# Centred output weights, a fused norm and residual, and one ScalarE table set in a transformer block's tail

## What was changed

- Setup: the output weights are scaled as before and then lose their mean over the output features, so the projected rows have mean zero; the sum of the routing token is also kept.
- Norm and residual: instead of normalising `ao` on VectorE and adding on GpSimd, VectorE does `x = ao * r + x` in one instruction per tile for three rows of each half; GpSimd does a multiply and an add for rows 1 and 5.
- `xr`: made by ScalarE (Identity with scale and bias, one instruction per tile) instead of by VectorE; the routing products are taken from `x`, and mean and scale are put in afterwards on 16 columns.
- ScalarE's order: row 4's copy goes ahead of the first roots, the second half's roots ahead of the first gelus; `xr` rows are made between gelus and beside the groups of the loop.
- Tables: the set `natural_log_exp_and_others`, for Ln and Exp, is loaded explicitly.
- Rebases: the Ln ahead of the first three rebases is replaced by the exponent bits of the sum (a shift and a fused multiply-add on VectorE); the mantissa goes on as the start of the next group. Only the last group still has a Ln.

```diff
+                nc.scalar.preload_act_table_set(LOG_EXP)
                 input_roots(act, 0)
...
-                nc.vector.tensor_scalar(w_o[:, :, :], w_o[:, :, :], o_scale[:, 0:1], None, ALU.mult)
+                link(nc.vector.tensor_scalar(w_o[:, :, :], w_o[:, :, :], o_scale[:, 0:1], None, ALU.mult))
+                link(nc.vector.tensor_reduce(w_o_mean[:, :], w_o[:, :, :], AX.X, ALU.add))
+                link(nc.vector.tensor_scalar(w_o_mean[:, :], w_o_mean[:, :], 1.0 / D, None, ALU.mult))
+                nc.vector.tensor_tensor(w_o[:, :, :], w_o[:, :, :], w_o_mean[:, :, None].to_broadcast([P, 2, P]),
+                                        ALU.subtract)
+                link(nc.vector.tensor_reduce(route_sum[:, :], route_row[:, :], AX.X, ALU.add))
+                link(nc.vector.tensor_scalar(route_sum[:, :], route_sum[:, :], -1.0, None, ALU.mult))
...
+        ADDED_BY_POOL = (1, 5)
...
-                for b in range(B):
-                    pool.wait_ge(s_an, b + 1)
+                for k, b in enumerate(ADDED_BY_POOL):
+                    pool.wait_ge(s_rn, b // HALF_ROWS + 1)
                     row = slice(b * QB, (b + 1) * QB)
+                    nc.gpsimd.tensor_tensor(ao[:, row, :], ao[:, row, :],
+                                            vr[:, 0, row, None].to_broadcast([P, QB, D]), ALU.mult).then_inc(s_x2, 1)
+                    pool.wait_ge(s_x2, 2 * k + 1)
                     nc.gpsimd.tensor_tensor(x[:, row, :], x[:, row, :], ao[:, row, :], ALU.add).then_inc(s_x2, 1)
...
+                def xr_rows(b):
+
+                    act.wait_ge(s_xs, b // HALF_ROWS + 1)
+                    for i in range(b * QB, (b + 1) * QB):
+                        ins = nc.scalar.activation(xr[:, i, :], x[:, i, :], ACT.Identity,
+                                                   scale=vt[:, 0, i:i + 1], bias=shift[:, i:i + 1])
+                    ins.then_inc(s_xr, 1)
...
+                out_rows(HALF_ROWS)
                 layer_norm(0, 0)
-                for b in half(1):
+                for b in half(1)[1:]:
                     out_rows(b)
                 layer_norm(1, 0)
                 layer_norm(0, 1)
+                xr_rows(0)
+                xr_rows(1)
                 xr_copy(0)
+                layer_norm(1, 1)
                 gelus(0)
+                xr_rows(2)
                 gelus(1)
-                layer_norm(1, 1)
+                nc.scalar.preload_act_table_set(LOG_EXP)
+                xr_rows(3)
...
-                act.wait_ge(s_ra, 1)
-                nc.scalar.activation(ts[:, :], zsum[:, :], ACT.Ln).then_inc(s_ra, 1)
                 done = 2
                 for r in range(REBASES):
-                    act.wait_ge(s_r, 2 + 2 * r)
+                    act.wait_ge(s_r, 2 + r)
                     nc.scalar.activation(f[:, :], z[:, :], ACT.Exp).then_inc(s_ra, 1)
                     for b in range(done, min(done + GELUS_BESIDE[r], B)):
+                        xr_rows(b + 2)
                         gelus(b)
                     done += GELUS_BESIDE[r]
-                    act.wait_ge(s_r, 3 + 2 * r)
-                    n = GROUP_STEPS[r]
-                    nc.scalar.activation(ts[:, :], tt[:, n:n + 1], ACT.Ln,
-                                         scale=float(K_ROUTE ** -n * 2.0 ** -T_SHIFT)).then_inc(s_ra, 1)
-                act.wait_ge(s_r, 2 + 2 * REBASES)
+                    nc.scalar.preload_act_table_set(LOG_EXP)
...
-                        pe.wait_ge(s_u, 1)
+                        pe.wait_ge(s_u, 2)
...
-                def attention_norm(h):
+                def attention_added(h):
+
                     dve.wait_ge(s_rsq[0], h + 1)
                     s = tiles(h)
                     newton(dve, link, vr[:, 0, s], vg[:, 0, s], vt[:, 0, s])
-                    normed(ao, ao, half(h), lambda i: vr[:, 0, i:i + 1], s_an)
+                    dve.sem_inc(s_rn, 1)
+                    for b in half(h):
+                        if b not in ADDED_BY_POOL:
+                            for i in range(b * QB, (b + 1) * QB):
+                                ins = nc.vector.scalar_tensor_tensor(out=x[:, i, :], in0=ao[:, i, :],
+                                                                     scalar=vr[:, 0, i:i + 1], in1=x[:, i, :],
+                                                                     op0=ALU.mult, op1=ALU.add)
+                    link(ins)
...
+                def routing_dots(h):
+
+                    for i in range(HT * h, HT * (h + 1)):
+                        ins = nc.vector.tensor_tensor_reduce(out=ao[:, i, :], in0=x[:, i, :], in1=route_row[:, :],
+                                                             scale=1.0, scalar=0.0, op0=ALU.mult, op1=ALU.add,
+                                                             accum_out=dots[:, i:i + 1])
+                    link(ins)
+                    s = tiles(h)
+                    link(nc.vector.scalar_tensor_tensor(out=dots[:, s], in0=mv[:, s, 0], scalar=route_sum[:, 0:1],
+                                                        in1=dots[:, s], op0=ALU.mult, op1=ALU.add))
...
-                    normed(xr, x, half(h), lambda i: vt[:, 0, i:i + 1], s_xr)
...
                 attention_stats(0)
-                attention_norm(0)
+                attention_added(0)
                 input_stats(0)
                 attention_stats(1)
-                input_norm(0)
-                attention_norm(1)
-                routing_scores(0)
+                routing_dots(0)
+                input_scales(0)
+                attention_added(1)
                 input_stats(1)
-                input_norm(1)
-                routing_scores(1)
+                routing_dots(1)
+                input_scales(1)
...
+                def rebase(total):
+
+                    link(nc.vector.tensor_scalar(expo[:, :], total.bitcast(I32), 23, None, ALU.logical_shift_right))
+                    link(nc.vector.scalar_tensor_tensor(out=beta[:, :], in0=expo[:, :], scalar=LN2, in1=beta[:, :],
+                                                        op0=ALU.mult, op1=ALU.add))
+
+                def mantissa(total):
+
+                    link(nc.vector.tensor_scalar(tt[:, 0:1].bitcast(I32), total.bitcast(I32), MANTISSA, UNIT,
+                                                 ALU.bitwise_and, ALU.bitwise_or))
+
+                link(nc.vector.tensor_scalar(beta[:, :], zmax[:, :], -(EXP_BIAS + K_BITS) * LN2, None, ALU.add))
+                dve.wait_ge(s_ra, 1)
+                total = zsum[:, 0:1]
                 for r in range(REBASES):
 
+                    rebase(total)
                     nc.vector.tensor_scalar(z[:, :], u[:, :], beta[:, 0:1], CLIP, ALU.subtract, ALU.min)\
                       .then_inc(s_r, 1)
-                    link(nc.vector.memset(tt[:, 0:1], 1.0))
+                    mantissa(total)
```

More of the change, by code:

```diff
@@ L8 @@
 U32 = mybir.dt.uint32
+I32 = mybir.dt.int32
 ALU = mybir.AluOpType
@@ L33 @@
 K_ROUTE = 8.0
+T_SHIFT = 16
 REBASE = 13
-T_SHIFT = 16
+K_BITS = 3
+EXP_BIAS = 127
+MANTISSA = 0x007FFFFF
+UNIT = 0x3F800000
 CLIP = 60.0
@@ L45 @@
 LN2 = 0.6931471805599453
-LOG_K = 2.0794415416798357
 LOG_SHIFT = 32
+LOG_EXP = "natural_log_exp_and_others"
 class Chain:
@@ L89, in program @@
         o_scale = sb("o_scale", [P, 1])
+        w_o_mean = sb("w_o_mean", [P, 2])
         lam_in = sb("lam_in", [P, 4, H * DH])
@@ L94, in program @@
         route_row = sb("route_row", [P, D])
+        route_sum = sb("route_sum", [P, 1])
         w1 = sb("w1", [P, LIGHT + HEAVY])
@@ L978, in program @@
         s_rsq = [sem(f"s_rsq{k}") for k in range(3)]
-        s_an = sem("s_an")
+        s_rn = sem("s_rn")
         s_x2 = sem("s_x2")
+        s_xs = sem("s_xs")
+        ADDED_BY_POOL = (1, 5)
         s_u = sem("s_u")
@@ L1019, in program @@
             u_col = tmp("u_col", [P, QB, B])
+            dots = tmp("dots", [P, TILES])
+            shift = tmp("shift", [P, TILES])
             xr_t = tmp("xr_t", [P, 2, N])
@@ L1034, in program @@
             beta = tmp("beta", [B, 1])
+            expo = tmp("expo", [B, 1], I32)
             ts = tmp("ts", [B, 1])
@@ L1163, in _ @@
                 layer_norm(0, 1)
+                xr_rows(0)
+                xr_rows(1)
                 xr_copy(0)
+                layer_norm(1, 1)
                 gelus(0)
+                xr_rows(2)
                 gelus(1)
-                layer_norm(1, 1)
+                nc.scalar.preload_act_table_set(LOG_EXP)
+                xr_rows(3)
                 act.wait_ge(s_r, 1)
                 nc.scalar.activation(e[:, :], z[:, :], ACT.Exp, accum_out=zsum[:, :]).then_inc(s_ra, 1)
-                act.wait_ge(s_ra, 1)
-                nc.scalar.activation(ts[:, :], zsum[:, :], ACT.Ln).then_inc(s_ra, 1)
                 done = 2
                 for r in range(REBASES):
-                    act.wait_ge(s_r, 2 + 2 * r)
+                    act.wait_ge(s_r, 2 + r)
```

(80 more changed lines are left out.)

## The computation

```python
def layernorm(x): return (x - mean(x)) / sqrt(var(x) + 1e-5)

x = x + layernorm(O @ W_o.T)                 # O: 256 features of the heads
y = layernorm(x)
xr = y / max(norm(y), 1e-12) * 128 ** 0.5    # gammas are folded into w1
light = gelu(xr @ w1_l + b1_l) @ w2_l + b2_l
heavy = gelu(xr @ w1_h + b1_h) @ w2_h + b2_h
s = y @ routing_token
b = -relu(s)
for _ in range(50):                          # eps = 0.1, k = 8
    a = eps * log(k) - eps * logsumexp((s + b) / eps)
    b = -relu(s + a)
scores = exp((s + a + b) / eps); top_k(scores, 128)
x = x + layernorm(light + heavy on the 128 chosen tokens of each row)
```

## The kernel as it stood

| | |
|---|---|
| median of 3 runs | 885.75 us |
| the profiled execution's own time | 884.21 us |
| its span in the trace | 882.4 us |
| TensorE matmul busy | 702.9 us (80%) |
| VectorE busy | 692.6 us (78%) |
| ScalarE busy | 543.7 us (62%) |
| GpSimd busy | 399.4 us (45%) |
| mean granted TensorE clock | 0.89 of full speed |

### Profiler output for the unedited kernel

One profiled execution on the slowest core, in us unless ns is written; L12 is line 12 of the kernel. 1 busy time (PEld: TensorE's weight loads), 2 busy tenths in 40 slices (PEclk: granted clock), 3 DMA queues, 4 the chain that ended last, 5 costly groups with the idle time before them and its releaser, 6 DMA issues. The chain is left out here.

```text
span 882.4 us, 24386 instructions
## 1 busy us (share of the span) xinstructions
PE 702.9 (80%) x7456; PEld 415.7 (47%) x7456; DVE 692.6 (78%) x1787; ACT 543.7 (62%) x1009; POOL 399.4 (45%) x975
## 2 busy tenths in 40 slices
PE   1867399999989989998998998999987756498910
PEld 1434265555545544554554554555542752366700
DVE  6674587889878877886986896889861589688997
ACT  1654126777757776775775775777776455477514
POOL 4464224556545554553653554555546322001143
PEclk9998658999989998997997997999989788699955
DMA  4799941221221221221221222122000000000003
GB/s 125 272 405 408 377 99 42 67 62 51 68 69 45 60 54 45 66 67 34 58 66 46 58 58 64 45 67 53 21 2 2 1 1 0 1 1 0 2 0 95
DMA packets 67658, 67.38 MB, mean 76 GB/s; under 512 B 10017, under 2 KB 58210, under 8 KB 67554
## 3 DMA queue, kind: packets, MB, share of 16 engines
q1 hardware_dynamic: 67554, 65.90, 23.8%
HBM read 33.23 MB, written 31.72 MB: 74 GB/s over the span
## 5 line engine op out<-in xcount | busy, mean ns | idle before, releaser
L906 DVE TENSOR_REDUCE nmax<-psum 128x1 f32<-128x512 f32 (+3 forms) x768 | 408.9, 593 | 79.8 <-PE psum L750 78.8
L877 ACT ACTIVATE probs<-psum 128x512 f32<-128x512 f32 x640 | 347.9, 597 | 156.7 <-PE psum L778 155.0
L683 POOL TENSOR_SCALAR_AFFINE_SELECT probs<-probs 128x256 f32<-128x256 f32 (+1 forms) x448 | 188.1, 440 | 220.3 <-ACT probs L877 220.1
L746 PE MATMUL psum<-k_st,q_st 48*128 48x512 bf16 (+3 forms) x1024 | 267.3, 319 | 15.4 <-DVE psum L956 13.8
L778 PE MATMUL psum<-q_st,k_st 51*128 51x512 bf16 (+3 forms) x1024 | 220.0, 311 | 22.4 <-issue 16.6
L748 PE MATMUL psum<-diag_r,diag_l 64*128 64x128 bf16 x1024 | 209.8, 227 | 0.0
L750 PE MATMUL psum<-diag_r,diag_l 64*128 64x64 bf16 x1024 | 187.2, 195 | 0.0
L795 PE MATMUL psum<-probs,v_aug 128*17 128x512 f32 (+3 forms) x2048 | 171.8, 456 | 1.2 <-POOL probs L683 1.2
L750 PEld LDWEIGHTS psum<-diag_r,diag_l 64*128 64x128 bf16 x1024 | 102.8, 101 | 42.8 <-issue 7.6
L778 PEld LDWEIGHTS psum<-q_st,k_st 51*128 51x128 bf16 x1024 | 70.0, 96 | 91.2 <-ACT probs L877 41.8
L748 PEld LDWEIGHTS psum<-diag_r,diag_l 64*128 64x128 bf16 x1024 | 100.4, 98 | 7.7 <-issue 1.1
(11 more groups left out here) (159 smaller groups left out, 875.0 us busy)
## 6 DMA issues: line engine op xcount, KB each, us to landing
q_st<-q_scratch SPq DMA_DIRECT2D x128, 96.0 KB, 2.3
k_st<-k_scratch SPq DMA_DIRECT2D x128, 96.0 KB, 2.4
q_scratch<-probs SPq DMA_DIRECT2D x16, 384.0 KB, 4.3
k_scratch<-probs SPq DMA_DIRECT2D x16, 384.0 KB, 4.1
v_scratch<-v_out SPq DMA_DIRECT2D x8, 544.0 KB, 5.5
v_aug<-v_scratch SPq DMA_DIRECT2D x64, 68.0 KB, 1.9
q_scratch<-probs SPq DMA_DIRECT2D x16, 256.0 KB, 4.3
k_scratch<-probs SPq DMA_DIRECT2D x16, 256.0 KB, 4.1
```

What stands on the lines that cost most here:

```text
L683: ins = nc.gpsimd.affine_select(out=v, in_=v, compare_op=ALU.is_ge, fill=0.0, base=0, pattern=[[0, v.shape[1]], [1, P]], channel_multiplie ...
L746: nc.tensor.matmul(bank[:, a * w:(a + 1) * w], q_st[r0:r0 + KR, s, qb * P:w], k_st[r0:r0 + KR, s, 0:w], start=True, stop=False)
L877: nc.scalar.activation(probs[:, p % 2, g, j % 2], psum[:, exp_bank(p, j), :], ACT.Exp, scale=SCALE).then_inc(s_prob, 1)
L906: nc.vector.tensor_reduce(nmax[:, p % 2, qb, combos[0]:combos[-1] + 1:2], bank[:, 0:len(combos) * w].rearrange("p (a n) -> p a n", n=w), A ...
```

## On the chip

Change in run time: -0.63%.

The changed kernel takes 879.84 us (median of 16 runs, 877.52 to 882.45) against 885.8 us (16 runs, 882.15 to 887.78): a ratio of 0.9937, 95% interval 0.9922 to 0.9952, or some 5.6 us less by that ratio. Its profiled execution took 881.82 us, one of its slower ones, with a span of 880.1 us, so the two spans differ by only 2.3 us.

| stage (us) | before | after | difference |
|---|---|---|---|
| start to attention's first VectorE instruction | 103.92 | 110.88 | +6.96 |
| attention, to VectorE's first instruction in the last block | 583.15 | 584.73 | +1.58 |
| from there to ScalarE's first copy of projected rows | 8.56 | 7.56 | -1.00 |
| from there to GpSimd's first multiply by the routing weights | 149.07 | 138.70 | -10.37 |
| from there to the end | 37.70 | 38.23 | +0.53 |

A forecast was written before the change was run, and what follows sets the result against it. The gain was to come from the tail, a chain carried by VectorE through layer norms, routing loop and top-k: 7 + 1.7 + 1.8 - 0.5 = 10 us less, giving 876 us, range 871 to 881.

The forecast's parts named there:

- Attention fills the first 690 us ... I expect nothing there: Attention stage: its matmuls, reductions and exponentials are untouched, so no change in time was expected there.
- The added VectorE work on the weights: Setup: the extra weight work was claimed to fall where VectorE already idles.
- The fused pass: Last block, VectorE: 12 fused tiles per half replace normalising; 3.2 us plus some 2.5 us of GpSimd's work, 5.7 per half.
- TensorE will not use all of that ... 7 us earlier, not 14: Last block: scores ready about 14 us earlier, but TensorE's order and ScalarE's rows leave the first exponential 7 us earlier.
- "two or three" loads: Last block: two or three ScalarE table loads of 1.28 us, for which VectorE waited, would go.
- The rebases: Routing loop: the first loses a load and a logarithm, worth 1.7 us; three later ones gain 0.6 us each, 1.8 in all.
- The last, short group: Routing loop's last group: about 0.5 us comes back, as ScalarE has 1.6 us more to do.
- The end: End of the kernel, bound by VectorE and GpSimd: claimed to keep its time.
- The way to end slower: Attention's 640 tiles: the shared set's exponential some 5% slower, time near 895 us; chance of ending slower 0.04.

## Afterwards

### Why the prediction came out right, and the step that failed

The main cause of the measured 879.84 us: a tail (from the first projected rows of the last block to the first use of the routing weights, 149.07 us before) shorter by 10.4 us, 8.0 of which the shared Ln and Exp set gives by itself, less some 7 us that the projection stage ahead of attention lost because two new small tensors moved the DMA buffers off multiples of 256 bytes. With the buffers put back and nothing else altered the kernel takes 869.5 us; with the shared set alone, in the kernel before, it takes 875.82 us, less than with the whole change.

- **"Attention fills the first 690 us ... I expect nothing there": this step failed.** The forecast looked at instructions and not at where tensors lie. Attention started at 110.88 us instead of 103.92 us. Moving the buffers of the kernel before by 64 bytes, and nothing else, gave a start at 110.36 us and 893.8 us in place of 885.1 us; 128 bytes gave 110.63 us and 893.3 us in place of 884.4 us; 256 bytes from the old place, in the changed kernel, gave a start at 103.86 us. The stage ends 0.6 us behind SyncE's last issue of a write to the HBM scratch, in all eight traces, and the added time lies in that issuing: 65.2 to 65.3 us of it with the buffers at multiples of 256 bytes, 71.3 to 71.7 us with them 64 or 128 bytes behind. Once issued, a write landed sooner (3.5 us behind its issue by the median of the 384 KB writes to the query scratch, 4.3 us before), and the DMA engines moved 382 GB/s between 35 and 90 us, 407 before, 406 with the buffers back. With `probs` alone put back it was 66.3 us of issuing, 405 GB/s and 873.2 us, so the scratch writes that read `probs` bear most of it. The Trainium skill's page "DMA: Bandwidth & Descriptors", section "How a descriptor splits into AXI transactions", says that the pieces a transfer is split into must begin at addresses divisible by 256 bytes, so one that begins elsewhere fetches unused bytes and may need one piece more. No run here shows the pieces, and why an issue takes longer stays open.
- **The added VectorE work on the weights was hidden, as forecast.** VectorE was done with it at 99.16 us and waited 11.73 us.
- **The fused pass, forecast at 5.7 us a half, took 5.20 and 5.14 us.** The scores were ready 17.2 us earlier in the last block, forecast 14. The passes give 12.2 us of this: normalising and `xr` took VectorE 22.5 us, the fused passes 10.3 us.
- **"TensorE will not use all of that ... 7 us earlier, not 14": right.** The first exponential came 7.65 us earlier in the block (70.35 against 78.00 us). VectorE waited 9.16 us for TensorE's turn of the scores, which stood behind the hidden matmuls of row 1. TensorE had idled 15.38 us until row 0's `xr` came at 738 us and 4.06 us for ScalarE's first gelus, held behind the second half's roots; its granted clock was 0.50 of full speed, its level of 1.2 GHz, from 738 to 746 us and averaged 0.63 from 754 to 762 us. The ten matmuls of row 1 took 7.28 us there, and 4.70 us in the kernel before, at 2.4 GHz. ScalarE's four tiles and load then held the exponential another 1.5 us after its input was ready.
- **But the forecast gave most of those 7 us to the passes, and most belong to the tables.** It counted the passes as 11 of its 14 us and "two or three" loads as the rest. From the first projected rows to the first exponential it was 69.44 us before and 62.79 us after; 65.18 us with the shared set alone; 67.81 us with everything but the explicit loads of that set. So the tables bring 4.3 us alone and 5.0 us on top of the rest, the rest 1.6 us alone and 2.4 us on top of the tables. Over the whole tail, which includes the loop, the tables bring 8.0 us alone (141.11 us) or 5.2 us on top, the rest 5.2 us alone (143.89 us) or 2.4 us on top; each way together 10.4 us. The two shares overlap, since either spares loads in the loop.
- **The rebases: sizes right, reason half right.** The first gained 1.87 us (forecast 1.7), the later ones 0.65 us each (forecast 0.6). With the shared set and the old logarithms a group already took 11.99 us against 12.58; the exponent bits bring another 0.06 us. The last, short group, forecast 0.5 us longer, was 0.3 us shorter (10.11 against 10.41 us).
- **The end, forecast unchanged, took 38.23 us instead of 37.70 us.** The eight output writes were issued over 11.25 us, before over 10.24 us; with `heavy` at a multiple of 256 bytes it was 10.23 us.
- **The way to end slower, an exponential some 5% slower in the shared set, did not occur.** An attention exponential took 597 ns with either set, over 640 of them. The Trainium skill's page "ScalarE: Activation LUTs", section "Table sets: the hidden batching unit", lists Ln and Exp together in `natural_log_exp_and_others`; the trace agrees, Ln and Exp run 0.03 us apart there.

The terms of the forecast added up to 10 us less, all in the last block, and the last block gained 10.84 us by the traces: 7.65 to the first exponential, 1.87 and 1.95 in the rebases, 0.30 in the last group, less 0.93 from the loop's last exponential to the end. The measured 5.6 us is that gain less the loss ahead of it. That the time still lay within the forecast range of 871 to 881 us is in part luck: without the loss that nobody counted it is 869.5 us, below the range. Left open: the stages account for 2.3 us between the two profiled executions, and attention itself varied from 577.5 to 584.7 us over the eight profiles with no order by address, so how the last 2 or 3 us of each median divide is not settled.

### What to carry to other kernels

Where a stage waits for DMA writes, look up the SBUF start addresses of their buffers before and after any change that declares a tensor, however small, and keep them at multiples of 256 bytes (declare small tensors last, or pad). Look then at the engine that issues the writes as well as at the rate at which they move. Test the cheap part of a bundled change alone: here one table set was worth more than the bundle that it came in (875.82 against 879.84 us), because the bundle also moved the buffers. Work moved off an engine is paid only up to the next wait, so follow the freed time to the instruction that it should release, in program order of the engine that holds it.

### What the runs showed of the hardware

- Writes out of SBUF buffers that start 64 or 128 bytes behind a multiple of 256 bytes took SyncE longer to issue: 71.3 to 71.7 us for 104 scratch writes in four kernels, 65.2 to 65.3 us in three with the buffers at multiples of 256 bytes. The stage that they fill moved 382 to 389 GB/s instead of 406 to 407 and ended 6 to 7 us later, at 110.1 to 110.9 instead of 103.8 to 103.9 us. Eight output writes went from 10.2 to 11.25 us.
- Each of the two tensors of 8 and 4 bytes per partition took up 32 bytes and moved every buffer declared behind it; moving them by 64 bytes cost the kernel before about 9 of 885 us.
- Without an explicit load, ScalarE loaded a table at every change between Ln and Exp. A load took 1.28 us, began 0.02 us behind the activation ahead of it (which ended at 779.89 us in the kernel before, the load running from 779.91 us), and the next activation began 0.01 us behind it, at 781.20 us. Loading one set that holds both, `natural_log_exp_and_others`, took the kernel from 884.4 to 875.8 us, and an exponential of 128x512 took 597 ns from either set.
- VectorE and GpSimd normalise heads side by side at the start of the last block, and who gets ahead can change: in one run GpSimd's two passes took 3.83 us instead of 4.91 us, VectorE's first ended later, and the first projected rows came 10.22 us behind the block's start, 7.4 to 8.6 us in the other seven.
